# Stores by halves and another order of loads in attention; two units' mixing and layer norm moved from the coupled stage into retention

## The edit

In attention, the stores of units 0 and 1 go in two column halves: the first half of each at once, the second ("store") behind the placing of v=0. A load of v=0 or 1 waits for its half alone. The loads of v=2 and v=3 are moved behind v=0's chunks, v=3's in front of and v=2's behind the placing of v=1's shift. ScalarE's copy of the shift row becomes an event of its own ("row"), put next to "place", and later ones of both are held until after the next chunk's exponentials. At the end of the first coupled stage, alpha, beta, add and the statistics of units 2 and 3 go into retention, where GpSimd does the add; unit 1 is normalised by VectorE, 18 and 4 filler matmuls and a load of the square root's table are put in, and retention's first scores no longer wait for the last `ln_xt` copy, which its first output now does.

```diff
 # attention_events
-    ev += [... ("proj", 1, "v"), ("minus", 0), ("shift", 0)]
-    ev += [("load", 0), ("place", 0), ("take", 1, "v"), ("diagonal", 2), ("load", 2), ("normalise", 1), ("awake", 6)]
-    ev += maxima(1)[:5]
+    ev += [... ("proj", 1, "v"), ("minus", 0), ("shift", 0), ("row", 0)]
+    ev += [("load", 0), ("place", 0), ("take", 1, "v"), ("diagonal", 2), ("store", 1), ("store", 0)]
+    ev += [("normalise", 1), ("awake", 14)] + maxima(1)[:5] + [("awake", 6)]
...
-        if v + 3 < HALVES:
+        if 0 < v < HALVES - 3:
             ev.append(("load", v + 3))
...
-                if e[0] == "evac" and v + 1 < HALVES:
-                    held.append(e)
+                if e[0] in ("evac", "place") and v + 1 < HALVES:
+                    held += [("row", e[1])] * (e[0] == "place") + [e]
...
-            ev += [("minus", 1), ("xt", 1), ("shift", 1), ("place", 1)] + maxima(2)
+            ev += [("minus", 1), ("xt", 1), ("shift", 1), ("row", 1), ("load", 3), ("place", 1), ("load", 2)] + maxima(2)
 # attention_stage
+            if u < 2:
+                return (half_stored[u], 96) if b == 0 else (rest_stored[u], 96)
...
-                eng.dma_start(scratch[:, 8 * r:8 * r + 8, :], high).then_inc(stored, 16)
+                eng.dma_start(scratch[:, 8 * r:8 * r + 8, cols], high).then_inc(stored, 16)
...
+                elif e[0] == "store":
+                    for k in "kq":
+                        store_parts(sp, e[1], k, slice(HT, UT), rest_stored[e[1]])
 # coupled_events
-           ("beta", 0), ("g3", 1, last), ("zc", 1, last), ("alpha", 1), ("add", 0), ("beta", 1), ("zcopy", 1, last), ("tcol", 1),
-           ("poly", 1), ("alpha", 2), ("alpha", 3), ("add", 1), ("stats", 0), ("stats", 1),
-           ("beta", 2), ("norm", 0), ("add", 2), ("beta", 3), ("norm", 1), ("add", 3), ("xt", 0), ("xt", 1),
-           ("stats", 2), ("stats", 3)]
+           ("beta", 0), ("g3", 1, last), ("zc", 1, last), ("alpha", 1), ("add", 0)]
+    if retention_follows:
+        ev += [("stats", 0), ("zcopy", 1, last), ("tcol", 1), ("table",), ("awake", 18), ("beta", 1), ("add", 1), ("stats", 1),
+               ("std", 0), ("std", 1), ("norm", 0), ("norm_too", 1), ("poly", 1)]
+        return ev + [("xt", 0), ("xt", 1), ("awake", 4)]
 # retention_events
+    ev = [("alpha", first), ("beta", first), ("add", first)]
+    more = [[("stats", first), ("std", first), ("alpha", second), ("beta", second), ("norm", first), ("add", second)],
+            [("stats", second), ("std", second)], [], [("norm", second), ("qbd", 0)]]
     for u in range(AHEAD):
-        ev += [e for part in inputs(u) for e in part] + [("xt", u + 2)]
+        for part, rest in zip(inputs(u), more if u == 0 else [[]] * 4):
+            ev += [e for e in part if e != ("qbd", 0)] + rest
+        ev.append(("xt", u + 2))
 # retention_stage: "add" on GpSimd; units 2 and 3 no longer normalised ahead of the events
-            for u in HANDED:
-                ln.deviation(act, u)
-            for u in HANDED:
-                ln.normalise(act, u)
...
-                        pe.wait_ge(ln.xt_ready, UNITS)      # before the first scores
...
+                    if n == 0:
+                        pe.wait_ge(ln.xt_ready, UNITS)      # before the first outputs
```

More of the change, by code:

```diff
@@ L84, with __init__ @@
 class LayerNorm:
-    def __init__(self, nc, ctx, mem, tag):
+    def __init__(self, nc, ctx, mem, tag, on_vector=()):
         def sem(name):
@@ L104, in __init__ @@
         self.turned = sem("turned")
+        self.on_vector = on_vector
+        self.xn_too = sem("xn_too") if on_vector else None
         self.xt_ready = sem("xt_ready")
@@ L115, in statistics, with on_scalar @@
         last.then_inc(self.var_ready, 1)
+    def on_scalar(self, u):
+        return sum(i not in self.on_vector for i in range(u + 1))
     def reciprocals(self, dve, chain, u):
@@ L127, in normalise @@
     def normalise(self, act, u):
-        act.wait_ge(self.rstd_ready, u + 1)
+        act.wait_ge(self.rstd_ready, self.on_scalar(u))
         for i in range(TPU * u, TPU * (u + 1)):
@@ L142, in normalise_on_vector @@
             nc.vector.tensor_scalar(self.xn[:, i, :], self.x_res[:, i, :], self.mv[:, i, 0:1],
-                                    self.rstd[:, i:i + 1], ALU.subtract, ALU.mult).then_inc(self.xn_ready, 1)
+                                    self.rstd[:, i:i + 1], ALU.subtract, ALU.mult
+                                    ).then_inc(self.xn_too if u in self.on_vector else self.xn_ready, 1)
     def deviation(self, act, u):
@@ L152, in turn @@
     def turn(self, pe, u):
-        pe.wait_ge(self.xn_ready, TPU * (u + 1))
+        if u in self.on_vector:
+            pe.wait_ge(self.xn_too, TPU * (self.on_vector.index(u) + 1))
+        else:
+            pe.wait_ge(self.xn_ready, TPU * self.on_scalar(u))
         for t in range(TPU):
@@ L224, in attention_events @@
     ev += [("proj", 0, "q"), ("take", 0, "k"), ("take", 0, "q"), ("diagonal", 0), ("proj", 0, "v"), ("take", 0, "v"), ("load", 1)]
-    ev += [("std", p) for p in range(1, UNITS)] + [("awake", 6)] + maxima(0) + [("proj", 1, "v"), ("minus", 0), ("shift", 0)]
-    ev += [("load", 0), ("place", 0), ("take", 1, "v"), ("diagonal", 2), ("load", 2), ("normalise", 1), ("awake", 6)]
-    ev += maxima(1)[:5]
+    ev += [("std", p) for p in range(1, UNITS)] + [("awake", 6)] + maxima(0) + [("proj", 1, "v"), ("minus", 0), ("shift", 0), ("row", 0)]
+    ev += [("load", 0), ("place", 0), ("take", 1, "v"), ("diagonal", 2), ("store", 1), ("store", 0)]
+    ev += [("normalise", 1), ("awake", 14)] + maxima(1)[:5] + [("awake", 6)]
     held, due = [], []
@@ L372, in attention_stage @@
         hi_ready, lo_ready = sem("hi_ready"), sem("lo_ready")
-        parts_stored, first_stored = sem("parts_stored"), sem("first_stored")
+        parts_stored = sem("parts_stored")
+        half_stored, rest_stored = ([sem(f"{name}_stored{i}") for i in range(2)] for name in ("half", "rest"))
         qk_loaded = [sem(f"qk_loaded{i}") for i in range(4)]
@@ L432, in parts_of, with parts_done, store_parts @@
             return tuple(t.bitcast(F32R) for t in first)
-        def parts_done(u):
-            return (first_stored, 96) if u == 0 else (parts_stored, 96 * u)
-        def store_parts(eng, u, k, stored):
+        def parts_done(u, b=1):
+            if u < 2:
+                return (half_stored[u], 96) if b == 0 else (rest_stored[u], 96)
+            return parts_stored, 96 * (u - 1)
+        def store_parts(eng, u, k, cols, stored):
             n = "kq".index(k)
-            high, low = (t.bitcast(F32) for t in parts_of(u, k))
+            high, low = (t[:, cols].bitcast(F32) for t in parts_of(u, k))
             scratch = dram["parts"][u % 2][n].rearrange("(h r) t -> h r t", r=32)
@@ L443, in store_parts @@
             for r in ((0, 2), (0, 1))[n]:
-                eng.dma_start(scratch[:, 8 * r:8 * r + 8, :], high).then_inc(stored, 16)
+                eng.dma_start(scratch[:, 8 * r:8 * r + 8, cols], high).then_inc(stored, 16)
             eng.wait_ge(lo_ready, place_of[u, k])
             r = (1, 2)[n]
-            eng.dma_start(scratch[:, 8 * r:8 * r + 8, :], low).then_inc(stored, 16)
+            eng.dma_start(scratch[:, 8 * r:8 * r + 8, cols], low).then_inc(stored, 16)
         @block.sync
@@ L473, in _ @@
                             sp.wait_ge(qk_loaded[2 * b + u % 2], 80 * (u // 2))
-                    store_parts(sp, u, k, parts_stored)
+                    if u == 1:
+                        store_parts(sp, u, k, slice(0, HT), half_stored[u])
+                    else:
+                        store_parts(sp, u, k, slice(0, UT), parts_stored)
+                elif e[0] == "store":
+                    for k in "kq":
+                        store_parts(sp, e[1], k, slice(HT, UT), rest_stored[e[1]])
                 elif e[0] == "load":
@@ L478, in _ @@
                     cols = slice(HT * b, HT * (b + 1))
-                    sp.wait_ge(*parts_done(u))
+                    sp.wait_ge(*parts_done(u, b))
                     if v < 4:
@@ L743, in _ @@
                         for part in "kq":
-                            store_parts(act, 0, part, first_stored)
+                            store_parts(act, 0, part, slice(0, HT), half_stored[0])
                 elif e[0] == "take":
@@ L761, in _ @@
                         nc.scalar.copy(w_out[k][:, :], bank[:, 0:E]).then_inc(w_ready, 1)
-                elif e[0] == "shift":
+                elif e[0] == "row":
                     v = e[1]
-                    bank = in_bank(act, e)
+                    bank = in_bank(act, ("shift", v))
                     if v >= 1:
@@ L951, with __init__, alpha, beta @@
 HANDED = (2, 3)
+class Mixing:
+    def __init__(self, nc, ctx, mem, ln, tag):
+        sb = lambda name, shape: ctx.enter_context(nc.sbuf_tensor(f"{tag}_{name}", shape, F32))
+        sem = lambda name: ctx.enter_context(nc.semaphore(f"{tag}_{name}"))
```

(125 more changed lines are left out.)

## What the kernel has to compute

```python
def attention(x):            # 16 heads of 8 dims
    g = mha(x, w_in_g, ...)                              # over the 256 tokens of a sequence
    l = mha(x.reshape(8, 16, 16, 128), w_in_l, ...)      # over windows of 16 tokens
    return concat([g, l]) @ w_f.T + b_f
def coupled(x):              # 3 cycles; t = tanh-like output of a small net of gelus
    for _ in range(3):
        x = x + coupling_strength(x) * twist(x)          # per token scalar
def retention(x):            # 8 heads, decay mask, group norm, silu gate
    q, k, v = xpos(x @ w_q), xpos(x @ w_k), x @ w_v
    out = group_norm((q @ k.T * mask) @ v)
    return (silu(x @ w_g) * out) @ w_p + b_p
# x -> attention -> coupled -> retention -> coupled
```

## The kernel as it stood

| | |
|---|---|
| median time | 481.5 us |
| profiled execution: its time, its span | 475.05 us, 473.2 us |
| busy: TensorE, VectorE, ScalarE, GpSimd | 86%, 60%, 53%, 23% |
| mean granted clock of TensorE | 0.933 of full speed |
| first shift row copied by ScalarE (L767) | at 24.48 us |
| ScalarE idle before its 16 copies of shift rows (L767), until TensorE's transpose L919 | 28.3 us |

### Profiler output for the unedited kernel

One profiled execution on the slowest core, in us unless ns is written; L12 is line 12 of the kernel. 1 busy time (PEld: TensorE's weight loads), 2 busy tenths in 40 slices (PEclk: granted clock), 3 DMA queues, 4 the chain that ended last, 5 costly groups with the idle time before them and its releaser, 6 DMA issues. The chain is left out here.

```text
span 473.2 us, 9079 instructions
## 1 busy us (share of the span) xinstructions
PE 406.1 (86%) x3350; PEld 236.0 (50%) x3350; DVE 282.7 (60%) x698; ACT 248.9 (53%) x498; POOL 109.9 (23%) x150
## 2 busy tenths in 40 slices
PE   5658799899999999999699899818999998969991
PEld 4446455556556556556353633214555466653330
DVE  7826655475747476564425648595464666764857
ACT  6214354665666655746466856676413432316664
POOL 8470410935242151600011000002632122100000
PEclk9867879899999999999799999966999999999996
DMA  7897446158775578468211030000000000003003
GB/s 216 275 232 163 138 109 196 61 123 230 189 238 146 133 229 234 145 158 260 68 69 51 19 73 0 1 0 1 0 1 1 0 2 1 2 0 90 0 1 89
DMA packets 36316, 46.67 MB, mean 99 GB/s; under 512 B 4785, under 2 KB 25649, under 8 KB 35697
## 3 DMA queue, kind: packets, MB, share of 16 engines
q1 hardware_dynamic: 35408, 44.52, 34.8%
q10 hardware_dynamic: 864, 1.57, 1.0%
HBM read 25.93 MB, written 18.58 MB: 94 GB/s over the span
## 5 line engine op out<-in xcount | busy, mean ns | idle before, releaser
L775 ACT ACTIVATE a_probs<-a_st 128x512 f32<-128x512 f32 x192 | 103.7, 597 | 47.5 <-PE a_st L824 27.0
L670 DVE TENSOR_REDUCE a_mx<-a_work 128x2 f32<-128x512 f32 x128 | 84.0, 686 | 41.5 <-PE a_work L910 41.3
L910 PE MATMUL a_work<-a_kst,a_qbd 128*128 128x256 f32 x256 | 63.8, 337 | 4.1 <-DMA a_qbd<-scratch_parts 3.1
L910 PEld LDWEIGHTS a_work<-a_kst,a_qbd 128*128 128x128 f32 x256 | 45.3, 205 | 35.3 <-DVE a_mx L670 20.7
L591 POOL TENSOR_SCALAR w_rest<-const,a_own_head 128x256 f32<-128x256 f32 x56 | 51.0, 936 | 50.3 <-DVE const L652 28.1
L824 PE MATMUL a_st<-a_qbd,a_kst 128*128 128x512 f32 x128 | 52.3, 426 | 4.1 <-ACT a_probs L775 3.2
L844 PE MATMUL a_pv<-a_probs,a_vx 128*32 128x256 f32 x512 | 42.7, 406 | 0.1
L601 POOL TENSOR_TENSOR a_o_nrm<-a_o_val,a_o_rec 128x512 f32<-128x512 f32 x7 | 9.0, 1279 | 114.9 <-issue 47.9
L828 PE MATMUL a_st<-a_qbd,a_kst 128*128 128x512 f32 x64 | 30.4, 504 | 3.9 <-DMA a_qbd<-a_mrow 3.1
L1531 DVE TENSOR_TENSOR r_masked<-r_s,const 128x1024 f32<-128x1024 f32 x16 | 19.4, 1214 | 17.8 <-PE r_s L1664 17.8
L824 PEld LDWEIGHTS a_st<-a_qbd,a_kst 128*128 128x128 f32 x128 | 24.3, 196 | 9.0 <-ACT a_probs L775 5.5
(11 more groups left out here) (208 smaller groups left out, 735.7 us busy)
## 6 DMA issues: line engine op xcount, KB each, us to landing
a_kst<-scratch_parts SPq DMA_DIRECT2D x16, 512.0 KB, 4.9
a_qbd<-scratch_parts SPq DMA_DIRECT2D x32, 128.0 KB, 4.5
a_qbd<-scratch_parts SPq DMA_DIRECT2D x32, 120.0 KB, 5.9
scratch_parts<-a_khi SPq DMA_DIRECT2D x14, 256.0 KB, 3.1
scratch_parts<-a_qhi SPq DMA_DIRECT2D x14, 256.0 KB, 4.1
scratch_o<-a_o_raw SPq DMA_DIRECT2D x7, 512.0 KB, 2.9
f_xp<-ln_xt SPq DMA_DIRECT2D x4, 512.0 KB, 5.9
scratch_parts<-a_klo SPq DMA_DIRECT2D x7, 256.0 KB, 3.3
```

Source lines behind the costliest of these rows:

```text
L670: nc.vector.tensor_reduce(mx[:, AJ * qt + j:AJ * qt + j + 2, g], bank[:, :].rearrange("p (h k) -> p h k", h=2), AX_X, ALU.max).then_inc(ma ...
L775: nc.scalar.activation(probs[n % 4][:, 512 * half:512 * (half + 1)], st[m % 3][:, :], ACT.Exp, scale=A_SCALE).then_inc(probs_ready, 1)
L910: ins = pe.matmul(bank[:, HT * i:HT * (i + 1)], q[:, g, j + i, at:at + P], k[:, g, HT * b:HT * (b + 1)], start=True, stop=True)
```

## A guess before measuring

The prediction took DMA to bound the opening and VectorE and ScalarE the hand-over; 3.8 (opening) + 5.2 (hand-over) + 1.0 (later row copies) = 10.0 us off 481.5 gave 471.5 us, 8 in 10 between 464 and 478.

## Measured

Run time went down by 2.6%.

The changed kernel took 464.78 us (median of four, 461.92 to 465.75) against 480.78 us of the kernel before (477.08 to 487.28): a ratio of 0.9736, 95% interval 0.9683 to 0.9789. The ratio is taken over those executions alone in which the kernel is in the faster of its two states, the medians over all, so that it isn't their quotient. In the profiled executions the span fell from 473.2 to 462.1 us, by 11.1 us, and the mean granted clock of TensorE rose from 0.933 to 0.970.

What follows compares the result with a forecast made beforehand.

Steps and rivals of the forecast that it cites:

- halving the stores: Opening: 1.5 MB less has to land before the first loads, so first scores come near 31 us, 3.8 us earlier.
- the loads of v=2 and v=3: Opening: these loads go behind the first placing; v=2's, behind the second placing, has one whole half-batch to land.
- The shift row is copied at 24.48 us whatever the stores do: Opening: copy time independent of the stores, with 14 filler matmuls and five maxima behind it on TensorE.
- Halves go in shorter rows: Opening: up to 5.9 us at 267 GB/s, but shorter rows; 3.8 us expected at the first scores.
- The lead of the opening stays 3.8 us: Opening: the 3.8 us gained at the first scores enters the sum for the whole kernel as 3.8 us.
- Copying and placing the shift row one chunk later: Attention: copying the shift row one chunk later frees some ScalarE waits, 1 us.
- The hand-over is bound by VectorE and ScalarE: Coupled stage to retention: VectorE and ScalarE busy 12.54 and 10.63 us of 14, while TensorE idles 8.51 us.
- the new order and the fillers: Hand-over: reordered work and clock-keeping fillers bring first retention scores to 335.2 instead of 340.35 us, 5.2 us in all.
- The estimate: Hand-over: laid end to end with the same durations, the first projection moves from 321.66 to about 317.3 us.
- The strongest way to slower: Projections: TensorE starved, clock near 0.67, later placings each hold scores half a microsecond; ends at 483 us; slower 0.04.
- The sum: Whole kernel: 3.8 + 5.2 + 1.0 = 10.0 us off 481.5, thus 471.5 us.

## Review

### Why the prediction was right, and which of its terms was not

The main cause of the outcome is two chains made shorter. In the opening, half of the stores no longer lies ahead of the first loads, and in the hand-over from the coupled stage to retention, half of the units' mixing and layer norm no longer lies ahead of the first projections. With the attention part alone the kernel took 470.0 us, a ratio of 0.987; with the hand-over alone 473.75 us, 0.990; both together 464.8 us, 0.974. In the profiled executions that is 4.4 and 6.7 us of the 11.1 us of span. Of the 4.4 us, 3.6 are the halved stores: with them whole again attention ended only 0.8 us earlier than before the change.

- *The opening is bound by DMA, and halving the stores brings the first scores from 34.8 to about 31 us, 3.8 us earlier.* Right: 31.01 us. Of twelve stores of 256 KB (three each for the keys and the queries of two units) half the bytes, 1.5 MB, went behind the placing. That the stores are the cause is shown: with them whole again, and all else as changed, the first scores came at 35.20 us and the time was 471.4 us instead of 464.7 on the same chip. The prediction also said that the loads of v=2 and v=3 (v counts the half-batches) go behind the first placing. They were there before: issued at 30.53 and 33.44 us, behind a placing at 27.55. So they had no part in the 3.3 us by which the placing moved.
- *The shift row is copied at 24.48 us whatever the stores do.* Not so, though it cost nothing. ScalarE issues half of these stores itself and was done at 20.96 us before and at 18.10 with halves. Its next copies came 2.9 us earlier, TensorE no longer waited 1.57 us for them, and the row was copied at 22.46 us. The placing was bound by something else, the loads ahead of it in its queue: it follows their end by 0.1 us in either kernel.
- *Halves go in shorter rows, so less is gained than 5.9 us.* The reason was not the right one. From 14.5 to 18.5 us, where all traffic is stores, rows of 2 KB moved 291 GB/s and rows of 1 KB 274 GB/s, at a DMA share of 0.96 and 0.94. The Trainium skill ("DMA: Bandwidth & Descriptors", Specifications) puts the line rate at transfers of 512 B and more; by that, 1 KB rows should lose little, and the trace agrees (6% less). The gain was short already at the first load, which waits for the first stores and went 2.6 us earlier; the placing went 3.3 us earlier. What else than bytes made up that wait isn't shown.
- *The lead of the opening stays 3.8 us.* Too small at first. TensorE's granted clock from 30 to 40 us was 0.53 before and 1.00 after, so v=0's work ran faster (17.9 us from its first scores to those of v=1, then 15.3), and the lead was 8.0 us by the transposes of v=3's shift. In three other profiles with this same opening it was 5.8, 6.3 and 7.6 us, so 8.0 is the upper end. About half of the growth isn't due to the stores: with them whole, the clock there was 1.00 too, and the stretch from the first scores to v=3's transposes shrank from 48.2 to 46.1 us, against 44.0 in the changed kernel. The other edits of the opening, such as the added fillers, were not run one by one.
- *Copying and placing the shift row one chunk later frees ScalarE waits, worth 1.0 us.* Wrong in its sign for attention; this is the term that failed. ScalarE's idle time before the row copies did fall, from 28.3 to 5.0 us, but attention was shorter without the holding, with 30.4 us of that idle time. The placing of v=3's row went out 4.2 us behind the transposes instead of 0.8, and TensorE waited 2.1 us for it. Of the 8.0 us, 3.6 were gone by the end of attention. With nothing held, attention ended 5.0 us earlier and TensorE's matmuls waited 1.6 us for placed rows instead of 6.6. (In the kernel before it was 4.0 us, 2.0 of them at the very first placing.) The median time was the same with and without the holding. The prediction had this cost in its sentence on the slower side, at half a microsecond a placing, and should have put it into the sum.
- *The hand-over is bound by VectorE and ScalarE; the new order and the fillers bring retention's first scores 5.2 us closer.* Right in mechanism, short in size: 6.7 us (24.8 instead of 31.5). The estimate laid the first projections at 4.4 us earlier; within the stretch they came 4.9 us earlier (12.8 us behind the last coupled matmuls' end before, 7.9 after), and the rest of it shrank by another 1.8 us, with the projections at full clock. Without the fillers the stretch took 26.9 us: the clock is 2.1 of the 6.7 us, the order 4.6. Up to the first projection the order did what was estimated (4.5 us); behind it the gain was the clock's. That split is of single profiles. In the time, the kernel without fillers took 469.8 us, no less than the one with the old hand-over (470.0). The Trainium skill ("TensorE: Matmul & The Clock Gate", Part 1) says that the throttled state is the default and that activity releases it; the trace agrees, with a granted clock of 0.67 behind 8.51 us of idling before and 1.00 behind the fillers after.
- *The strongest way to slower, TensorE starved among the projections.* It did not happen: TensorE was busy for 15.57 of the 17.0 us of the projections, at a clock of 1.00.
- *The sum.* 3.8 + 5.2 + 1.0 = 10.0 us was forecast. By the same terms it was 8.0 - 3.6 + 6.7 = 11.1 us of span, and by the ratio of 0.974 (0.968 to 0.979) 10 to 15 us of time. The agreement with the span owes something to errors that cancel: 4.2 us too little for the opening and 1.5 for the hand-over, 4.6 us too much for the rows. The median, 464.8 us, is 6.7 us under the 471.5 of the forecast and only just inside its range from 464.

What stays open is what a faster attention is worth at the end. Without the holding, attention was 5.0 us shorter in one profile, and the median time the same within 0.2 us. Open is also how the hand-over's share of the time divides between order and fillers.

### What to carry to other kernels

Where a DMA queue is full at the start, ask how many bytes truly stand ahead of the first use and move the others behind it; here 1.5 MB moved brought 3.8 us at the first scores and some 3.5 at the end of attention. Where two engines share a serial tail, hand over to the next stage only what its first instructions read, and give the waiting TensorE filler work. An engine's idle time before a small copy was no gain to be had here, where the copy starts a long chain (copy, four DMAs, first scores): look at what comes behind it, and send that off first.

### What was not expected of the hardware

The clock granted in a coupled stage that is the same in all these kernels differs from execution to execution. In the first of the two stages it was 1.00 in five traces and 0.96 in the three others (the hand-over alone, nothing held, whole stores). From attention's last update to the start of the stage's last matmuls that was 42.7 and 44.2 us. The last coupled stage, in the kernel before, the changed one, the one with nothing held and the one without fillers (the granted clock is the third number from the right):

```profile
418.00:473.00 55.00, 40.15 (x202) 18.59 (x202) 32.49 (x106) 29.94 (x58) 0.00 (x0) 0.92 0.15 39
```

```profile
407.00:462.00 55.00, 40.05 (x202) 18.49 (x202) 32.50 (x106) 29.82 (x58) 0.00 (x0) 0.94 0.15 39
```

```profile
403.00:459.00 56.00, 42.12 (x205) 19.66 (x203) 32.69 (x107) 29.99 (x58) 0.00 (x0) 0.91 0.14 36
```

```profile
410.00:468.00 58.00, 43.26 (x205) 21.01 (x203) 32.51 (x106) 30.00 (x58) 0.00 (x0) 0.88 0.15 37
```

From the last projection of retention to the end they took 55.2, 55.2, 56.9 and 58.1 us, in the order shown, and the four other traces 56.8 or 56.9, so a single span says nothing on differences below some 3 us. The Trainium skill ("TensorE: Matmul & The Clock Gate", Part 1) calls the number of slow matmuls at a kernel's start variable from run to run; these rows agree in so far as the granted clock varies too.
